# Delta phase: the batch loop rotated by one turn, its large transfers begun behind the next turn's first key transposes

### What is the reference?

```python
xn = _layernorm(x, axis=-1)                 # x: 8 x 512 x 256, fp32
s = _L0_attn_ref(xn, ...)                   # 16 heads of 64: projections, causal convolution of 4 taps, silu,
                                            # rope, norms, gated delta rule, head norm, gate, output projection
g = _silu(_L0_ffn_ref(xn, ...))             # two layers of local attention and feed-forward
x = x + s * g

def step(S, inp):                           # the delta rule, for each of the 512 tokens
    qt, kt, vt, at, bt = inp
    ot = einsum('bhd,bhde->bhe', qt, S) + D_param * sum(qt * kt) * vt
    kS = einsum('bhd,bhde->bhe', kt, S)
    S_new = at * (S - bt * kt[:, None] * kS[None]) + bt * kt[:, None] * vt[None]
```

### What was edited?

The loads of `conv_weights` are issued for the group that is projected in this turn, behind a wait on `kbT_rdy` for the first tile of `sub`, ahead of `inverse_io`; before, they were issued for the next group behind the wait on `cv_ps` late in the turn before. The xnT load goes with them. The store, the gate load and the xio load are issued in the turn in which `now` is the second group, not the first. On every engine the turns before the loop are five instead of four, those behind it two instead of three, and the loop's body starts and ends one turn later.

```diff
         def turn(b, step):
-            now, mid, sub, conv, load = (group(b, step + k) for k in range(5))
+            now, mid, sub, conv = (group(b, step + k) for k in range(4))
+            if sub and conv:
+                sp.wait_ge(kbT_rdy, 1 + val(sub[0], NT, 1))
+                sp.sem_inc(passed, 1)
+                conv_weights(conv[0], conv[1])
+                if now and conv[1] == 0:
+                    sp.dma_start(flat(xnT), scratch["xnT"][conv[2], :, :, :]).then_inc(xn_in, 16)
             if sub:
                 inverse_io(sub[0], sub[1] % 2)
-            if conv and load:
-                conv_weights(load[0], load[1])
-            if now and now[1] == 0 and conv:
-                sp.dma_start(flat(xnT), scratch["xnT"][now[2] + 1, :, :, :]).then_inc(xn_in, 16)
             if now and now[1] == 2 and conv:
                 sp.wait_ge(g_ps, 1 + val(mid[0], 2, 2))
                 sp.sem_inc(passed, 1)
                 sp.dma_start(flat(xnG), scratch["xnT"][now[2] + 1, :, :, :]).then_inc(xg_in, 16)
-            if done(now) is not None:
-                store(done(now))
+            if now and now[1] == 1 and late(now[2], 1):
+                store(now[2] - 1)
                 sp.wait_ge(zT_ps, 1 + 2 * now[2])
                 sp.sem_inc(passed, 1)
                 sp.dma_start(flat(gate), scratch["gate"][now[2], :, :, :]).then_inc(gate_in, 16)
...
-        for step in range(-3, 1):
+        for step in range(-3, 2):
             turn(0, step)
         with sp.Fori(0, B - 1) as b:
-            for step in range(1, NG + 1):
+            for step in range(2, NG + 2):
                 turn(b, step)
-        for step in range(1, NG):
+        for step in range(2, NG):
             turn(B - 1, step)
```

### Where does the old version spend its time?

One profiled execution on the slowest core, in us unless ns is written; L12 is line 12 of the kernel. 1 busy time (PEld: TensorE's weight loads), 2 busy tenths in 40 slices (PEclk: granted clock), 3 DMA queues, 4 the chain that ended last, 5 costly groups with the idle time before them and its releaser, 6 DMA issues.

```text
span 4294.0 us, 88915 instructions
## 1 busy us (share of the span) xinstructions
PE 3923.3 (91%) x31336; PEld 2650.1 (62%) x31336; DVE 2875.9 (67%) x6250; ACT 1872.3 (44%) x3972; POOL 1584.3 (37%) x1422
## 2 busy tenths in 40 slices
PE   5999999999999999669999998998999989989987
PEld 4555555555555555337776776766767767767675
DVE  3666666666666666388886776877867868878751
ACT  2444444444444444245553544545545535445431
POOL 2111111111111111045664564655645655646542
PEclk9999999999999999889999898998988999989975
DMA  2000000000000000211111111112111111111110
GB/s 105 1 16 1 16 1 16 1 16 1 16 1 16 1 16 1 68 25 33 20 32 40 32 20 37 32 20 47 25 46 21 33 37 27 28 37 32 20 39 6
DMA packets 299139, 105.72 MB, mean 25 GB/s; under 512 B 273264, under 2 KB 286832, under 8 KB 297840
## 3 DMA queue, kind: packets, MB, share of 16 engines
q1 hardware_dynamic: 298624, 99.24, 9.8%
HBM read 73.78 MB, written 25.95 MB: 23 GB/s over the span
## 4 chain that ended last, share of the span: by engine, by line
PE 41%; DVE 8%; issue 4%; ACT 3%; POOL 2%; DMA 0%; SPq 0%; DVEq 0%; POOLq 0%; ACTq 0%
PE d_ps L1858 6%; PE d_ps L2037 3%; PE d_ps L1959 3%; PE d_ps L2052 3%; PE d_ps L1947 3%; PE d_ps L1932 3%; PE d_ps L1836 3%; DVE d_acc L1522 3%; PE d_ps L2071 3%; PE d_ps L1894 2%; PE d_ps L1985 1%; PE d_ps L1911 1%; PE d_ps L1903 1%; PE d_ps L1969 1%; PE d_ps L1873 1%
## 5 line engine op out<-in xcount | busy, mean ns | idle before, releaser
L231 POOL TENSOR_TENSOR f_qk<-f_m 128x512 f32<-128x512 f32 x128 | 162.3, 1273 | 1394.0 <-DVE f_m L416 1394.0
L1522 DVE SCALAR_TENSOR_TENSOR d_acc<-d_ps,d_cw,d_acc 128x511 f32<-128x511 f32 (+2 forms) x576 | 425.3, 743 | 69.3 <-ACT d_acc L1292 54.1
L1858 PE MATMUL d_ps<-d_xnT,d_wqkv 128*128 128x512 f32 x768 | 397.1, 643 | 10.3 <-DVE d_acc L1522 10.3
L316 ACT ACTIVATE f_pr<-f_sm,f_nb,f_qsc 128x256 f32<-128x256 f32 (+1 forms) x512 | 289.2, 566 | 160.9 <-DVE f_nb L453 159.0
L715 PE MATMUL f_ps<-f_m,f_w 128*128 128x512 f32 (+1 forms) x768 | 338.0, 594 | 14.5 <-DVE f_m L497 14.5
L1292 ACT ACTIVATE d_acc<-d_ps,d_cw 128x512 f32<-128x512 f32 x192 | 148.3, 774 | 323.8 <-PE d_ps L1858 323.0
L1159 POOL TENSOR_TENSOR d_qk<-d_m 128x512 f32<-128x512 f32 x128 | 162.1, 1266 | 314.3 <-DVE d_m L1533 308.4
L447 DVE CUSTOM_DVE_ANT_0 f_sm<-f_ps,f_mask 128x256 f32<-128x256 f32 (+1 forms) x512 | 179.8, 387 | 135.2 <-PE f_ps L621 128.9
L1164 POOL TENSOR_TENSOR d_rn<-d_ss,d_mhalf 128x8 f32<-128x8 f32 x128 | 221.0, 1726 | 128.4 <-DVE d_ss L1543 125.1
L715 PEld LDWEIGHTS f_ps<-f_m,f_w 128*128 128x128 f32 (+1 forms) x768 | 134.1, 178 | 214.7 <-issue 210.9
L646 PE MATMUL f_ps<-f_v,f_pT 128*128 128x64 f32 x1792 | 237.0, 273 | 19.3 <-DVE f_pT L461 19.3
(11 more groups left out here) (211 smaller groups left out, 9353.7 us busy)
## 6 DMA issues: line engine op xcount, KB each, us to landing
d_wqkv<-in_dwqkv SPq DMA_DIRECT2D x33, 768.0 KB, 4.6
blocks_scratch<-d_LT SPq DMA_DIRECT2D x128, 64.0 KB, 2.0
d_T<-inverse_scratch SPq DMA_DIRECT2D x128, 64.0 KB, 2.1
f_xin<-in_x SPq DMA_DIRECT2D x9, 512.0 KB, 4.3
d_xnT<-xnT_scratch SPq DMA_DIRECT2D x9, 512.0 KB, 6.5
xnT_scratch<-f_xT SPq DMA_DIRECT2D x8, 512.0 KB, 3.4
gate_scratch<-f_gate SPq DMA_DIRECT2D x8, 512.0 KB, 2.9
d_xnG<-xnT_scratch SPq DMA_DIRECT2D x8, 512.0 KB, 5.6
```

Source lines behind the costliest of these rows:

```text
L316: nc.scalar.activation(pr[:, u % AHEAD, j, k0:], sm[:, u % AHEAD, j, k0:], ACT.Exp, bias=nb[:, u % AHEAD, j:j + 1], scale=qsc[:, 0, w, h:h ...
L1522: V.scalar_tensor_tensor(out=a[:, k:], in0=ps[:, CV_BANK[n], 0:T - k], scalar=cw[:, X, s * CT + t, TAPS - 1 - k:TAPS - k], in1=a[:, k:], o ...
L1858: last = mm(ps[:, CV_BANK[n], :], wqkv[:, X, k, t * P:(t + 1) * P], xnT[:, k, :], start=k == 0, stop=k == KC - 1)
```

### What were the times without the change?

| | before |
|---|---|
| median of 3 runs | 4289.51 us |
| all runs | 4289.12, 4289.51, 4318.97 us |
| profiled execution, span | 4294.0 us (its own device time was not recorded) |
| TensorE matmul busy | 3923.3 us, 91% |
| VectorE busy | 2875.9 us, 67% |
| ScalarE busy | 1872.3 us, 44% |
| GpSimd busy | 1584.3 us, 37% |
| mean DMA rate | 25 GB/s |
| loads of the group's weights (768 KB each) | 33, 4.6 us to landing |
| granted TensorE clock, mean | 0.940 |

### What was expected?

TensorE was taken as the limit of the delta phase. From 4289.5 us, 4.1 us per jump over 6 jumps, 25 us, came off, with the clock counted as zero: 4265 us, between 4245 and 4284 in 8 cases of 10.

### Did it help?

Faster: a run takes 0.89% less time than it did.

| | before | changed |
|---|---|---|
| median (11 runs each) | 4289.51 us | 4251.56 us |
| range | 4259.43 to 4318.97 us | 4240.22 to 4261.16 us |
| ratio to before | | 0.9911, 95% interval 0.9892 to 0.9931 |
| profiled execution: time, span | not recorded, 4294.0 us | 4251.56 us, 4249.7 us |
| granted clock, mean of the span | 0.940 | 0.954 |

The change saves 38 us, 0.9% (0.7 to 1.1%): little, but clear of the noise. The traced execution of the kernel before was a slow one (its span alone is longer than the median time), that of the changed kernel has the median time. So the traces lie 44 us apart, the medians 38.

What follows compares the result with a forecast made beforehand.

Steps and rivals of the forecast that it cites:

- the quiet branch: Delta loop's branch on TensorE: falls from 7.5 us to the feed-forward loop's 3.4, 4.1 us per jump, 25 us over 6.
- the clock as zero: Clock behind the jump, 0.70 against 0.90 in the ordinary stretch: a shorter pause may give a little back, counted as zero.
- the most that could be gained: TensorE's whole wait at the jump less the 1.6 us idle at an ordinary turn: (7.8 - 1.6) x 6 = 37 us.
- the jump's place: Delta loop's jump: one turn later, only the small transfers of the inverse are near; the jump itself stays.
- adds no work: Whole change: it adds and removes no work; no time was counted for this.
- The way to the slower side: First tiles: 1.25 MB of loads landing there stall each of 28 looped turns by 1.5 us, 42 us in all, 4307 us.
- the weights late: Weights' load in the delta phase: takes about 5 us to land, needed some 35 us later, so off the path.

### Why the time fell by 38 us where 25 were predicted

**The main cause.** The loop's jump was made to meet no large transfer: TensorE's branch took 7.53 us in the median before and 3.56 us after, six times over, which is 24 of the 38 us. The rest is the difference of two things that the prediction left out: some 23 us from the clock and the jump's new place, less 7.6 us for a convolution that nobody needs. A packet of 16 KB on a queue of the kind "instruction", taken here as TensorE's fetch, started 4.6 to 5.2 us behind the branch in the kernel before and 1.0 to 1.6 us behind it in the changed one, and took 1.0 to 1.3 us itself in both: under the large transfers the fetch is not slower but later. With the loads of weights and input alone moved, the branch took 3.61 us and the kernel 4274 us beside 4292 before, 18 us less (ratio 0.9958, 0.9931 to 0.9986). With the loop written out, so that there is no jump, the kernel before and the changed one take the same time (4215 and 4217 us, four executions each that scatter by 15 and 21 us). So what the new places of the transfers gain, they gain through the jump.

The second part of the gain came with the jump's new place, one turn later. The rotation, added to the moved loads, left the branch as it was (3.37 us) and brought the ratio to 0.9911 (0.9888 to 0.9935). With the store and its two loads moved as well it was 0.9894 (0.9869 to 0.9919) on the same chip; this last step is within the noise.

The Trainium skill, "Runtime: NRT & Kernel Launch", "Instruction fetch mechanics", says that a taken branch whose target is out of the sequencer's window forces a DMA fetch before execution goes on. The traces agree: the branch reads 83 ns where it falls through and 3.6 us where it is taken in quiet, and in the 6 us around the quiet jump the only DMA traffic was six packets on queues named "instruction".

**The term that was right.** The prediction took the quiet branch from the feed-forward loop at 3.4 us, a gain of 4.1 us per jump and 25 us in all. It came to 3.56 us and 24 us.

**The term that was wrong in size.** The prediction counted the clock as zero, since a dip might as well come elsewhere, and gave 37 us as the most that could be gained. The change gained 38 us, and the loop written out 77 us (4291.8 to 4215.0). In the traces, the 24 turns that hold the six jumps took 47.2 us less (1777.7 to 1730.5), 23 more than the branch explains. The same number of matmuls kept TensorE busy for 1625.4 us instead of 1653.5, and the time at the lower clock fell from 249 to 160 us. So the dips did not come elsewhere in full.

Part of this is the jump's place, which the prediction saw only as a way to get away from the transfers. A quiet jump ahead of the turn with `now` in the second group cost 3.0 us (that turn took 78.3 us with the jump ahead of it and 75.3 us without, transfers alike); ahead of the next turn it cost 1.2 us (67.6 against 66.4 us). At the first place it brings 4.0 us more at the lower clock into the turn, at the second none. Why the two places differ stays open. Another part may be chance: a few turns of either kernel, with no jump ahead of them, have the lower clock for 17 us in one piece and take 5 us more than their like. The trace of the kernel before has three of them in the 24 turns, that of the changed kernel one and its other traced execution none. Two such turns are 11 of the 23 us, and no experiment shows that the change makes them rarer.

**The step that was false.** The prediction said that the change adds no work. In its last loop turn the changed kernel convolves a group that does not exist, some 59 matmuls more, and takes 73.4 us where it took 65.8: 7.6 us lost. Written out, where this convolution falls away, the same turn took 63.5 us. That is why the span of the traced execution is only 44.3 us shorter: 47.2 us from the 24 turns and 4.2 us of lead at the first of them (2304.9 against 2309.1 us), less 7 us lost behind them. The lead is scatter: another execution of the changed kernel stood at 2311.0 us there.

**The way to the slower side did not come.** The prediction feared 1.5 us in each turn from loads landing under the first tiles. The turn behind that with `now` in the second group, with no jump ahead, took 66.1 us in the mean with the loads at the old place and 66.4 us with them at the new one (in the kernel with the loads alone moved), 65.0 us at least in both; and with the loop alone rotated, so that all large transfers still land on its start but the jump is gone, the turn with `now` in the second group took 73.9 us, the same as in the changed kernel. Nor are the weights late: they are first used 25 us after they are asked for (the prediction said 35), and no wait for them is among TensorE's waits.

### What carries over to other kernels?

Look in the profile at the loop's branch on TensorE and at the "issue" waits behind the jump on the other engines: the branch's time when taken, beside that of a loop in a quiet stretch, tells what transfers cost there, though no wait names them. Then try the jump at more than one place in the pipeline, and do not only ask what lands on it: the same quiet jump cost 3.0 us ahead of one turn and 1.2 us ahead of the next. Nothing here tells beforehand which place is cheap. A loop that is rotated past the last real step of a pipeline computes a step for nothing once; here it gave back a sixth of what was gained.

### What was not expected of the hardware?

- The same quiet jump cost 3.0 us at one place and 1.2 us at another (3.8 and 2.1 us by medians): at the first, 4.0 us more of the turn were at the lower clock, at the second none.
- Writing out seven iterations, 28 turns, showed no cost in instruction supply: the kernel was 1.7% faster (0.9829, 0.9767 to 0.9891), twice the gain of the change, and turns that had no jump were 0.6 us shorter.
